# Own lists of steps for the first and the last graphs of a five-engine pipeline

### What does this kernel compute?

```python
x = _layernorm(x + L0(x, adj))  # three GCN layers: adj @ (x @ W) + b, relu after the first two
x = _layernorm(x + L1(x, adj))  # e = leaky_relu(Wh1 + Wh2^T), where(adj > 0.5, e, -9e15), softmax, @ Wh, elu
x = _layernorm(x + L2(x, adj))  # relu(cat([x, adj @ x / deg]) @ W^T)
x = _layernorm(x + L3(x, adj))  # 8 heads: relu(tanh(A * (Xc @ Xp^T)) @ Xp)
```

### Which lines change?

The first four or so turns and the last five no longer come from the common list: each engine gets two lists with the graph written out in front of each step (negative numbers count from the last graph), and the common list runs for the turns between. Each engine does the same steps as before at both ends, in another order. `free`, which decides what a step waits for before it writes a PSUM bank, can look in a table of exceptions; the table is empty. The lists cut, TensorE's in full:

```diff
+FIRST = {
+    "sync": """
+        0.LA 0.LX 1.LA 1.LX 2.LA
+    """,
+    "gpsimd": """
+        0.xs0 0.xs1 0.xb 0.whole0 0.whole1 0.mask0 0.mask1 0.af0 0.whole2 0.mask2 0.whole3 0.af1 0.mask3 0.n1.0
+        0.n1.1 1.xs0 1.xs1 0.pL0 0.pL1 0.pL2 0.pL3 1.whole0 1.whole1 1.whole2 1.whole3 1.xb 0.n2.0 0.n2.1 1.n1.0
+        1.mask0 1.n1.1 0.af2 0.af3 1.mask1 2.xs0 2.xs1 1.mask2
+    """,
+    "scalar": """
+        0.xs0 0.aT0 0.aT1 0.xs1 0.aT2 0.aT3 0.deg 0.g0.0 0.g0.1 0.r0.0 0.r0.1 0.h0.0 0.h0.1 1.aT0 0.s1.0 0.s1.1
+        0.r1.0 1.aT1 0.h1.0 0.r1.1 0.h1.1 1.aT2 0.s2.0 0.s2.1 0.z0 1.xs0 1.xs1 0.z1 1.aT3 0.e0 0.z2 0.p0 0.e1
+        0.z3 0.e2 0.p1 0.p2 0.e3 1.g0.0 1.g0.1 0.p3 0.wv0 0.wv1 1.r0.0 1.r0.1 1.h0.0 1.h0.1 0.y0 1.s1.0 1.s1.1
+        0.y1 1.deg 1.r1.0 1.h1.0 1.r1.1 1.h1.1 0.er0 0.ex0 0.er1 0.ex1 1.s2.0 1.s2.1 0.zT0 0.zT1 0.G0 0.G1 0.A0
+        0.A1 2.xs0 2.xs1 2.aT0 2.aT1 2.aT2 2.aT3 1.z0 1.z1 1.z2 1.z3 1.e0 1.e1 2.g0.0 1.p0 1.e2 1.e3 2.g0.1 1.p1
+        0.vT0 0.vT1 1.wv0 1.p2 1.p3 1.wv1 2.r0.0 2.r0.1 2.h0.0 0.Xp0 0.Xp1 0.Xh0 0.Xh1 2.h0.1 1.y0 0.Xc0 2.s1.0
+        0.Xn0 2.s1.1 0.S0.0 0.Xn1 0.S0.1 1.y1 2.r1.0 1.er0 2.h1.0
+    """,
+    "vector": """
+        0.aT0 0.aT1 0.aT2 0.aT3 0.g0.0 0.g0.1 0.h0.0 0.h0.1 0.s1.0 1.aT0 0.s1.1 0.h1.0 0.h1.1 0.s2.0 0.s2.1
+        0.a2.0 0.n1.0 0.a2.1 0.n1.1 0.d0 0.d1 1.aT1 0.m0 1.aT2 1.aT3 0.m1 0.m2 0.m3 1.g0.0 1.g0.1 0.rs 0.wv0
+        0.wv1 1.h0.0 1.h0.1 0.y0 1.s1.0 1.s1.1 0.y1 1.h1.0 1.h1.1 0.er0 0.at0 0.er1 0.n2.0 1.s2.0 1.s2.1 0.at1
...
+    "tensor": """
+        0.aT0 0.aT1 0.aT2 0.aT3 0.a0.0 0.a0.1 0.w0.0 0.w0.1 1.aT0 1.aT1 1.aT2 0.s1.0 0.s1.1 0.a1.0 0.a1.1 0.s2.0
+        0.s2.1 1.aT3 0.a2.0 0.a2.1 0.bc 1.a0.0 1.a0.1 1.w0.0 1.w0.1 0.at0 1.s1.0 1.s1.1 0.at1 1.a1.0 1.a1.1
+        0.hp0 0.hp1 1.s2.0 1.s2.1 1.a2.0 1.a2.1 0.zT0 0.zT1 2.aT0 0.G0 0.G1 0.A0 0.A1 0.ag0 0.ag1 2.aT1 2.aT2
+        2.aT3 1.bc 2.a0.0 2.a0.1 0.vT0 0.vT1 2.w0.0 2.w0.1 0.Xp0 0.Xp1 1.at0 0.Xn0 0.Xn1 0.Xc0 2.s1.0 2.s1.1
+        0.S0 1.at1 0.S1 2.a1.0 1.hp0 0.PV0 0.S2 2.a1.1 1.hp1 0.Xc1 0.PV1 0.S3 2.s2.0 2.s2.1 0.PV2 0.S4 0.PV3
+        2.a2.0 0.S5 0.T0 1.zT0 0.PV4 1.zT1 0.S6 2.a2.1 0.PV5 0.S7 1.G0 1.G1 0.PV6 0.PV7 1.A0 0.T1 1.ag0 1.ag1
+        3.aT0 3.aT1 3.aT2 3.aT3 1.A1 2.bc 3.a0.0 3.a0.1 1.vT0 1.vT1 3.w0.0 3.w0.1 1.Xp0 1.Xp1
+    """,
+}
+LAST = {
...
+    "sync": """
+        -2.LX -5.out -1.LA -1.LX -4.out -3.out -2.out -1.out
+    """,
...
+    "gpsimd": """
+        -3.mask3 -4.n3.0 -4.n3.1 -3.pL0 -3.pL1 -3.pL2 -3.pL3 -2.whole0 -2.xb -2.whole1 -2.whole2 -2.mask0
+        -3.n2.0 -3.n2.1 -3.af0 -2.whole3 -2.mask1 -2.n1.0 -3.af1 -2.mask2 -3.af2 -2.mask3 -2.n1.1 -3.af3 -4.n4.0
...
+    "vector": """
...
+        -2.n3.0 -2.u1 -1.rs -2.ag1 -2.n3.1 -2.vT0 -2.vT1 -1.wv0 -1.wv1 -2.Xl0 -2.Xl1 -2.Xc0 -2.S0.0 -2.S0.1
+        -1.y0 -1.y1 -2.S1.0 -2.S1.1 -1.er0 -2.S2.0 -2.S2.1 -1.at0 -1.er1 -2.S3.0 -2.S3.1 -2.Xc1 -1.at1 -1.n2.0
+        -2.S4.0 -2.S4.1 -1.rdeg -1.n2.1 -2.S5.0 -2.S5.1 -2.S6.0 -2.S6.1 -1.zT0 -1.zT1 -2.S7.0 -2.S7.1 -2.T0
+        -1.G0 -2.T1 -2.n4.0 -1.G1 -2.n4.1 -1.u0 -1.ag0 -1.n3.0 -1.u1 -1.ag1 -1.n3.1 -1.vT0 -1.vT1 -1.Xl0 -1.Xl1
+        -1.Xc0 -1.S0.0 -1.S0.1 -1.S1.0 -1.S1.1 -1.S2.0 -1.S2.1 -1.Xc1 -1.S3.0 -1.S3.1 -1.S4.0 -1.S4.1 -1.S5.0
...
+    "tensor": """
+        -2.at0 -3.Xc0 -1.s1.0 -3.Xn0 -3.Xn1 -1.s1.1 -2.at1 -3.S0 -1.a1.0 -3.S1 -2.hp0 -3.PV0 -3.S2 -1.a1.1
+        -3.PV1 -3.S3 -3.Xc1 -2.hp1 -3.PV2 -3.S4 -1.s2.0 -1.s2.1 -3.PV3 -3.S5 -1.a2.0 -3.PV4 -3.S6 -3.PV5 -3.T0
+        -2.zT0 -2.zT1 -3.S7 -1.a2.1 -3.PV6 -3.PV7 -3.T1 -2.A0 -2.G0 -2.G1 -1.bc -2.A1 -2.ag0 -2.ag1 -2.vT0
+        -2.vT1 -2.Xp0 -2.Xp1 -1.at0 -2.Xc0 -2.Xn0 -2.Xn1 -2.S0 -1.at1 -2.S1 -1.hp0 -2.PV0 -2.S2 -1.hp1 -2.PV1
+        -2.S3 -2.Xc1 -2.PV2 -2.S4 -2.PV3 -2.S5 -2.PV4 -2.T0 -2.S6 -2.PV5 -1.zT0 -1.zT1 -2.S7 -1.G0 -2.PV6 -2.PV7
+        -2.T1 -1.G1 -1.A0 -1.ag0 -1.A1 -1.ag1 -1.vT0 -1.vT1 -1.Xp0 -1.Xp1 -1.Xc0 -1.Xn0 -1.Xn1 -1.S0 -1.Xc1
+        -1.S1 -1.PV0 -1.S2 -1.PV1 -1.S3 -1.PV2 -1.S4 -1.PV3 -1.S5 -1.PV4 -1.S6 -1.PV5 -1.S7 -1.T0 -1.PV6 -1.PV7
+        -1.T1
+    """,
+}
+TURNS = (-1, -5)
+
+
+EDGE = {
 }
...
 def walk(engine, step, graphs):
 
+    def listed(table):
+        for item in table[engine].split():
+            graph, name = item.split(".", 1)
+            step(name, int(graph) % graphs)
+
     plan = [(int(s[0]), s[2:]) for s in ORDER[engine].split()]
-    most = max(ahead for ahead, _ in plan)
-    for turn in range(-most, graphs):
+    listed(FIRST)
+    for turn in range(TURNS[0], graphs + TURNS[1]):
         for ahead, name in plan:
             if 0 <= turn + ahead < graphs:
                 step(name, turn + ahead)
+    listed(LAST)
 
 
 class Signal:
@@ -797,6 +903,11 @@
 
             def free(unit, b):
 
+                edge = EDGE.get(f"{b if b < B // 2 else b - B}.{unit}")
+                if edge is not None:
+                    for who, i, graph in edge:
+                        pe.wait_ge(last_read[who].sem, last_read[who].at(graph % B, i))
+                    return
                 for readers in BANK[unit][1:]:
                     who, i, back = next((r for r in readers if 0 <= b - r[2] < B), (None, 0, 0))
                     if who is not None:
```

More of the change, by code:

```diff
@@ L46 @@
     """,
+}
[21 more added lines that the diff above has]
+        0.wv1 1.h0.0 1.h0.1 0.y0 1.s1.0 1.s1.1 0.y1 1.h1.0 1.h1.1 0.er0 0.at0 0.er1 0.n2.0 1.s2.0 1.s2.1 0.at1
+        0.n2.1 1.a2.0 1.n1.0 1.a2.1 0.zT0 0.zT1 1.n1.1 1.d0 0.G0 0.G1 1.d1 0.rdeg 0.u0 0.ag0 0.n3.0 0.u1 2.aT0
+        2.aT1 2.aT2 2.aT3 0.ag1 1.m0 1.m1 0.n3.1 1.m2 2.g0.0 1.m3 2.g0.1 1.rs 0.vT0 0.vT1 1.wv0 1.wv1 2.h0.0
+        0.Xl0 2.h0.1 1.y0 0.Xl1
+    """,
[9 more added lines that the diff above has]
+}
@@ new lines @@
+LAST = {
[5 more added lines that the diff above has]
+        -3.n2.0 -3.n2.1 -3.af0 -2.whole3 -2.mask1 -2.n1.0 -3.af1 -2.mask2 -3.af2 -2.mask3 -2.n1.1 -3.af3 -4.n4.0
+        -4.n4.1 -1.xs0 -1.xs1 -3.n3.0 -3.n3.1 -2.pL0 -2.pL1 -2.pL2 -2.pL3 -1.whole0 -1.whole1 -1.whole2 -1.mask0
+        -1.mask1 -1.mask2 -2.n2.0 -1.whole3 -1.mask3 -2.af0 -1.xb -2.af1 -2.n2.1 -1.n1.0 -1.n1.1 -3.n4.0 -3.n4.1
+        -1.pL0 -2.af2 -2.af3 -2.n3.0 -2.n3.1 -1.pL1 -1.pL2 -1.pL3 -1.n2.0 -1.n2.1 -2.n4.0 -2.n4.1 -1.af0 -1.af1
+        -1.af2 -1.n3.0 -1.n3.1 -1.af3 -1.n4.0 -1.n4.1
+    """,
+    "scalar": """
+        -3.ex0 -4.S1.0 -4.S1.1 -4.S2.0 -2.r1.1 -2.h1.1 -3.er1 -4.Xc1 -3.ex1 -4.S2.1 -4.S3.0 -4.S3.1 -2.s2.0
+        -2.s2.1 -4.PV0 -4.S4.0 -4.S4.1 -3.zT0 -3.zT1 -4.S5.0 -4.S5.1 -2.deg -4.S6.0 -4.S6.1 -4.S7.0 -4.S7.1
+        -3.G0 -3.G1 -4.PV1 -3.A0 -1.xs0 -1.xs1 -1.aT0 -1.aT1 -1.aT2 -1.aT3 -3.A1 -2.z0 -2.z1 -2.z2 -2.z3 -2.e0
+        -2.e1 -1.g0.0 -2.p0 -2.p1 -1.g0.1 -2.e2 -2.e3 -3.vT0 -2.p2 -3.vT1 -2.wv0 -2.wv1 -2.p3 -3.Xp0 -1.r0.0
+        -3.Xh0 -1.r0.1 -1.h0.0 -1.h0.1 -2.y0 -3.Xp1 -3.Xh1 -1.s1.0 -3.Xc0 -3.Xn0 -3.Xn1 -1.s1.1 -2.y1 -3.S0.0
+        -3.S0.1 -1.r1.0 -2.er0 -2.ex0 -3.S1.0 -3.S1.1 -1.h1.0 -3.S2.0 -1.r1.1 -3.S2.1 -3.Xc1 -1.h1.1 -2.er1
+        -3.S3.0 -3.S3.1 -2.ex1 -1.s2.0 -1.s2.1 -3.PV0 -3.S4.0 -3.S4.1 -3.S5.0 -3.S5.1 -3.S6.0 -3.S6.1 -2.zT0
+        -2.zT1 -3.S7.0 -3.S7.1 -3.PV1 -1.deg -2.G0 -2.G1 -1.z0 -1.z1 -1.z2 -1.z3 -2.A0 -1.e0 -1.p0 -1.e1 -2.A1
+        -1.e2 -1.p1 -1.e3 -1.wv0 -1.p2 -1.p3 -2.vT0 -2.vT1 -1.wv1 -2.Xp0 -2.Xp1 -2.Xh0 -2.Xh1 -2.Xc0 -2.Xn0
+        -2.Xn1 -1.y0 -1.y1 -2.S0.0 -2.S0.1 -1.er0 -1.ex0 -2.S1.0 -2.S1.1 -1.er1 -1.ex1 -2.S2.0 -2.S2.1 -2.Xc1
+        -2.S3.0 -2.S3.1 -2.S4.0 -2.PV0 -2.S4.1 -2.S5.0 -2.S5.1 -1.zT0 -1.zT1 -2.S6.0 -2.S6.1 -2.S7.0 -2.S7.1
+        -1.G0 -2.PV1 -1.G1 -1.A0 -1.A1 -1.vT0 -1.vT1 -1.Xp0 -1.Xh0 -1.Xp1 -1.Xh1 -1.Xc0 -1.Xn0 -1.Xn1 -1.Xc1
+        -1.S0.0 -1.S0.1 -1.S1.0 -1.S1.1 -1.S2.0 -1.S2.1 -1.S3.0 -1.S3.1 -1.PV0 -1.S4.0 -1.S4.1 -1.S5.0 -1.S5.1
+        -1.S6.0 -1.S6.1 -1.S7.0 -1.S7.1 -1.PV1
+    """,
+    "vector": """
+        -4.Xc0 -2.s1.0 -4.S0.0 -4.S0.1 -2.s1.1 -3.y1 -4.S1.0 -4.S1.1 -2.h1.0 -3.er0 -4.S2.0 -4.S2.1 -3.at0
+        -2.h1.1 -3.n2.0 -4.Xc1 -4.S3.0 -4.S3.1 -3.er1 -3.at1 -2.s2.0 -2.s2.1 -3.n2.1 -4.S4.0 -4.S4.1 -2.a2.0
+        -4.S5.0 -4.S5.1 -4.T0 -2.n1.0 -4.S6.0 -4.S6.1 -3.zT0 -2.a2.1 -3.zT1 -4.S7.0 -4.S7.1 -2.n1.1 -2.d0 -3.G0
+        -3.G1 -3.rdeg -4.T1 -4.n4.0 -2.d1 -4.n4.1 -3.u0 -3.ag0 -3.n3.0 -1.aT0 -1.aT1 -1.aT2 -1.aT3 -3.u1 -2.m0
+        -3.ag1 -2.m1 -3.n3.1 -2.m2 -1.g0.0 -2.m3 -1.g0.1 -2.rs -3.vT0 -3.vT1 -2.wv0 -2.wv1 -3.Xl0 -1.h0.0
+        -1.h0.1 -2.y0 -1.s1.0 -1.s1.1 -3.Xc0 -3.Xl1 -2.y1 -3.S0.0 -3.S0.1 -3.S1.0 -3.S1.1 -2.er0 -2.at0 -3.S2.0
+        -3.S2.1 -2.n2.0 -1.h1.0 -3.S3.0 -3.S3.1 -3.Xc1 -1.h1.1 -3.S4.0 -3.S4.1 -1.s2.0 -2.er1 -1.s2.1 -2.at1
+        -3.S5.0 -3.S5.1 -2.n2.1 -1.a2.0 -1.n1.0 -3.S6.0 -3.S6.1 -3.T0 -3.S7.0 -3.S7.1 -2.zT0 -2.zT1 -1.a2.1
+        -1.d0 -1.n1.1 -3.T1 -3.n4.0 -3.n4.1 -1.d1 -2.G0 -2.G1 -1.m0 -1.m1 -1.m2 -1.m3 -2.rdeg -2.u0 -2.ag0
+        -2.n3.0 -2.u1 -1.rs -2.ag1 -2.n3.1 -2.vT0 -2.vT1 -1.wv0 -1.wv1 -2.Xl0 -2.Xl1 -2.Xc0 -2.S0.0 -2.S0.1
[3 more added lines that the diff above has]
```

(7 more changed lines are left out.)

### Where does the old version spend its time?

The page is one execution under the profiler, slowest core; times in us unless marked ns, Lnnn a source line. Parts: engine busy times, 40 slices in busy tenths (PEclk is TensorE's granted clock), DMA queues, the critical chain, the costliest instruction groups (busy, mean ns, idle before and its releaser), DMA issues.

```text
span 1290.9 us, 23221 instructions
## 1 busy us (share of the span) xinstructions
PE 1178.8 (91%) x8502; PEld 912.4 (71%) x8502; DVE 973.0 (75%) x1924; ACT 830.2 (64%) x1409; POOL 747.1 (58%) x952
## 2 busy tenths in 40 slices
PE   6688999999999999999999999999999999996854
PEld 5578778777777777777776867777786777774531
DVE  3457787887878788787878778787878878785845
ACT  2264767676676767677577767767676766765634
POOL 5147565684756567575656658475556747564321
PEclk8889999999999999999999999999999999997978
DMA  4101010020201001020101101020100202000000
GB/s 111 49 1 50 1 37 31 1 66 1 67 1 50 18 25 42 1 67 1 50 18 34 34 1 66 1 67 1 43 25 1 66 1 67 1 1 17 2 17 17
DMA packets 30768, 37.05 MB, mean 29 GB/s; under 512 B 4672, under 2 KB 22208, under 8 KB 30656
## 3 DMA queue, kind: packets, MB, share of 16 engines
q1 hardware_dynamic: 30656, 35.56, 8.7%
HBM read 27.17 MB, written 8.39 MB: 28 GB/s over the span
## 4 chain that ended last, share of the span: by engine, by line
PE 70%; POOL 18%; DVE 5%; issue 4%; ACT 1%; DMA 1%; POOLq 0%; SPq 0%; DVEq 0%; ACTq 0%
PE PS L791 47%; PE PS L947 9%; PE PS L934 9%; POOL x L345 6%; POOL rstd L340 4%; PE PS L808 3%; POOL sL L355 3%; POOL mask L372 2%; DVE attn L735 2%; POOL veps L337 1%; POOL nmean L338 1%; PE PS L955 1%; DVE stats L600 1%; PE PS L921 1%; DVE x L741 1%
## 5 line engine op out<-in xcount | busy, mean ns | idle before, releaser
L735 DVE TENSOR_TENSOR attn<-PS,adjF 128x1024 f32<-128x1024 f32 x256 | 302.1, 1217 | 34.6 <-PE PS L934 34.3
L536 ACT ACTIVATE attn<-attn 128x1024 f32<-128x1024 f32 x256 | 263.6, 1054 | 95.2 <-DVE attn L735 93.7
L367 POOL TENSOR_TENSOR mask<-adjH,adjL 128x512 f32<-128x512 f32 x64 | 82.7, 1305 | 188.3 <-PE PS L791 188.2
L337 POOL TENSOR_SCALAR veps<-mv 128x2 f32<-128x2 f32 x128 | 32.3, 252 | 230.2 <-DVE mv L604 222.0
L345 POOL TENSOR_SCALAR x<-x,nmean,rstd 128x256 f32<-128x256 f32 x256 | 142.4, 564 | 23.8 <-POOL rstd L340 23.8
L947 PE MATMUL PS<-attn,A 128*32 128x512 f32 x1024 | 134.1, 607 | 4.3 <-ACT attn L536 3.9
L596 DVE TENSOR_TENSOR xTL<-PS,xTH 128x512 fp32r<-128x512 f32 x96 | 65.7, 685 | 89.9 <-ACT xTH L452 62.5
L372 POOL TENSOR_SCALAR mask<-mask 128x512 f32<-128x512 f32 x64 | 124.2, 1941 | 5.6
L791 PE MATMUL PS<-adjH,sH 128*128 128x512 f32 x256 | 105.7, 413 | 15.6 <-DVE adjL L596 14.1
L384 POOL TENSOR_TENSOR adjF<-adjH,adjL 128x512 f32<-128x512 f32 x64 | 83.0, 1297 | 52.9 <-DVE attn L735 52.8
L791 PE MATMUL PS<-adjH,sL 128*128 128x512 f32 x256 | 101.2, 395 | 0.0
(11 more groups left out here) (147 smaller groups left out, 3722.5 us busy)
## 6 DMA issues: line engine op xcount, KB each, us to landing
adjN<-in_adj SPq DMA_DIRECT2D x16, 1024.0 KB, 5.5
x<-in_x SPq DMA_DIRECT2D x16, 512.0 KB, 3.9
out<-x SPq DMA_DIRECT2D x16, 512.0 KB, 2.9
raw<-in_L_gnn_W SPq DMA_DIRECT2D x4, 256.0 KB, 6.8
raw<-in_L_gnn_W SPq DMA_DIRECT2D x1, 512.0 KB, 4.8
raw<-in_L_gnn_Wp SPq DMA_DIRECT2D x2, 128.0 KB, 5.2
bias<-in_L_gnn_b SPq DMA_DIRECT2D x1, 128.0 KB, 4.5
raw<-in_L_gnn_C SPq DMA_DIRECT2D x8, 4.0 KB, 1.6
```

The source lines that it names most:

```text
L367: pool.tensor_tensor(mask[:, m, :], f32(adjH[p][:, m, :]), f32(adjL[p][:, m, :]), ALU.add)\
L536: act.activation(a[:], a[:], ACT.Tanh).then_inc(act_S.sem, 1)
L735: dve.tensor_tensor(attn[(2 * i + j) % 4][:], PS[:, first:first + 2, :], adjF[:, m:m + 1, :].broadcast_to([P, 2, N]), ALU.mult).then_inc(d ...
```

### How long did it take before?

| | |
|---|---|
| time, median of three | 1292.86 us |
| the profiled execution | 1292.68 us, span 1290.9 us |
| mean granted TensorE clock | 0.974 |
| busy share: TensorE, VectorE, ScalarE, GpSimd | 91%, 75%, 64%, 58% |
| TensorE busy, sum of the windows 0 to 160 us | 124.75 us, granted clock 0.69 to 1.00 |
| TensorE busy, 1000 to 1080 us | 77.95 of 80 us, granted clock 1.00 |
| TensorE busy, sum of the windows 1160 to 1291 us | 80.81 us, granted clock 0.50 to 1.00 |

### What was predicted before the run?

TensorE was taken to bound the turns between, so only the two ends could shorten: 5 us at the start, 8 at the end and 3 of clock and VectorE order, 16 us in all, giving 1277 us, range 1263 to 1288.

### Faster or slower?

Faster: a run takes 0.58% less time than it did.

The kernel with its own lists at both ends takes 1285.63 us (median of five runs, 1285.53 to 1288.11) against 1292.86: the ratio is 0.9942, 95% interval 0.9928 to 0.9955, so 7.2 us less. The forecast was 16 us less.

The account below looks back on a forecast made before the run.

Parts of the forecast that it names:

- the 8 us at the end: Last turns: products put behind output transposes fill TensorE's waits, 4.7 us in one turn and 3.1 us in the next.
- Only the ends can change: Turns between keep their order; only the first 150 us (TensorE idle some 35) and last 130 us (some 50) can shorten.
- The start, 5 us: First turns: 1 us from graph 1's first product starting sooner, 4 us from idle TensorE between 70 and 140 us.
- The chain behind graph 13's output transpose starts 4.7 us sooner, and the products moved behind it fill TensorE's wait: At the end: residual sum, norm, store and next norm stay a chain; three products (3.07 and 1.62 us) move behind the transpose.
- The second place, 3.1 us: In the next turn at the end, about 1.5 and 1.6 us of work move likewise, 3.1 us.
- Clock and VectorE's order, 3 us: At the end: less waiting may lift the granted clock, and VectorE's list around graph 14's attention is tighter; 3 us more.
- The way to slower: Graph 1's transposes precede graph 0's second support product; a load 10 us late gives about 1297 us; slower had chance 0.05.

Follow-up runs that it names:

- The end alone: Own lists for the last turns only, common list for the first ones, against the kernel before: 1287.90 us, ratio 0.9957.
- the start alone: Own lists for the first turns only, common list for the last ones, against the kernel before: 1292.49 us beside 1294.42, ratio 0.9986.

### Why was the prediction right in direction and wrong in size?

The forecast was 1277 us, from 5 us at the start, 8 us of products put behind the output transposes at the end, and 3 us of clock and VectorE order there. Measured: 1285.63 us, faster as forecast, by 7.2 us and not 16. The main cause of the gain is waiting that left the two ends: in the two traces TensorE was busy 1178.8 and 1178.4 us, and its idle time fell from 112.1 to 105.3 us. The main cause of the miss is that the 8 us at the end became 2.1 in these traces: there the restart hung on several paths of nearly the same length, of which the forecast counted one.

- **Only the ends can change: right.** The 741.7 us from graph 2's to graph 12's residual sum (VectorE's, at the end of the fourth layer) are the same before and after (741.68 and 741.72).
- **The start, 5 us: right in kind, too high.** In the two traces graph 2 came 4.2 us sooner. Over the three traces with the old start (338.49 to 340.85 us) and the five with the new one (336.20 to 337.76) the means differ by 2.9 us, and the one trace of before had the latest of the three. Graph 1's first product came 3.4 us sooner, not 1 (64.61 for 68.05), as its x load also ended 2.7 us sooner: graph 0's first layer ended sooner, and 1.4 of those 2.7 us were one product group at a better clock (24 matmuls in 3.12 us at a granted clock of 1.00, for 4.53 us at 0.63). That part is luck, as the forecast did not count it. What it did count, the load and then two splits, held: the product started 3.3 us after the load ended. Graph 0's attention was then 6.4 us ahead; 2.2 us were lost where the own list hands over to the common one. There TensorE waited 2.2 us for graph 1's third norm (1.2 before), and its granted clock fell to the lower level (1.2 GHz) for a part of the next stretch: from 200 to 220 us it was 0.91 in all five traces with the new start, and 1.00 in the three with the old.
- **The chain behind graph 13's output transpose starts 4.7 us sooner, and the products moved behind it fill TensorE's wait: the step that failed.** The output transpose did come sooner, by 3.7 us beyond the lead of the start (70.44 for 74.16 us from residual sum to residual sum); just ahead of it TensorE now waited 0.7 us for a copy by ScalarE. But the stretch from there to graph 14's transposes grew from 17.4 to 19.7 us, so 1.4 us were left. The forecast took the chain through the store and the norm for the only limit. With graph 14's output rows in a free buffer and no store to wait for, the kernel before took 1291.67 us, 1.8 us less by the ratio, and gained just 1.0 us in that place, where GpSimd's own list was full (a mask step of 1.94 us stands ahead of the norm), and 1.9 us in the next, where the third layer's statistics were ready only then. The moved products stand ahead of the third layer's neighbour product, so they lengthen TensorE's path to those statistics: its 60 third-layer matmuls ended 13.0 us after the residual sum began (1161.80 after 1148.79), for 7.2 before (1163.85 after 1156.69). TensorE's wait behind them, for sum, statistics and norm, is still 5.6 us (8.7 before), and nothing was left to fill it.
- **The second place, 3.1 us: 0.7 came.** Counted from graph 14's transposes its residual sum came 1.5 us sooner (46.25 us for 47.77), not 3.1. Only 1.0 us of the moved products had stood on the path: from the end of VectorE's last attention step to that sum it took 4.6 us in the three traces with the old end and 3.6 in the five with the new one. Then 0.8 us went back (17.03 for 16.23), as GpSimd's three adjacency copies (3.77 us) stand ahead of the norm there and the product path ends with it.
- That two paths tie is shown on the kernel after. With no store to wait for and the copies behind the norms it took 1285.57 us, and with the neighbour product of the last two graphs cut to one pass of three it took 1286.85 us, neither told apart from its own 1285.63. With both edits it took 1279.87 us. Cutting 7.7 us of TensorE work alone raised TensorE's wait from 11.1 to 18.6 us. That it was the order of the moved products that lengthened one of the two is read from the traces; no run changes that order alone.
- **Clock and VectorE's order, 3 us: size not known.** In the two traces it is 0.9 us in the last stretch and 0.5 of the 1.5 in the attention of graph 14. But with the new start and the old end that attention took 50.5 us at a granted clock of 0.86, where the trace of before had 47.8 at 0.94. The end alone was worth 5.6 us in measured time (3.4 to 7.8), the start alone 1.8 us (0.1 to 3.4); the traces of before and after put 3.0 and 4.2. Their sums agree, 7.4 and 7.2. What of the clock belongs to the order at the end, and what to the run, is open: single runs of the kernel before lay between 1289.8 and 1297.3 us, with mean clocks between 0.971 and 0.977.
- **The way to slower did not come.** It said that graph 1's early transposes would find their adjacency not yet loaded and hold up graph 0. Graph 0's first layer ended 2.7 us sooner, not later, and TensorE waited for an adjacency load only for the very first one (6.5 us). Its price does not follow from the forecast's terms either: 10 us on 1277 give 1287 us, or 1292 if the start's 5 us are lost too, and not 1297.

### What carries over to other kernels?

Before pricing a wait that stands on the chain that ends last, look for the next path that ends at the same instruction: the idle time in front of it on the engine named (here 1.0 and 3.0 us on GpSimd) and the times at which its other inputs are ready say how much can be won before another takes over; here 1.0 and 1.9 us were. Work moved into a wait fills it only if it stands, in its engine's list, behind the step that the waited-for chain needs from that engine; ahead of that step, as here, it moves the wait. And a gain of half a per cent should not be split between parts from one pair of traces, where single runs of one kernel differ by as much.

### What was not expected of the hardware?

The same list of instructions at the end ran at a granted clock of 0.94 in one trace and 0.86 in another, 47.8 and 50.5 us for the same stretch. In the first the clock stood at its full level from 1182.1 us to the end of the stretch; in the other it fell a second time, to 0.61 on average from 1201.2 to 1209.2 us. Shortly ahead of that fall TensorE had been busy 1.2 of 4 us; in the first trace it was busy 1.7 of 4 us at the same place, and the clock held. The Trainium skill, on the page TensorE: Matmul & The Clock Gate, Part 1, says that the moment at which the clock rises shifts by about 500 ns from run to run. These traces agree that the clock is not the same in every run, and show more: a whole further fall in one of two runs of the same list, 2.8 us in this one stretch. The new order of the end kept 46.2 to 46.7 us there in all five traces that have it.
